# Value projection first in the prologue of a gated attention and dequantized FFN kernel, and its output weight stored by tiles

### What does this kernel compute?

```python
def attention(latents, context, Wq, Wk, Wv, Wo):       # 8 batches, D 512
    hidden = concatenate([context, latents], axis=1)   # 128 + 128 rows
    q = latents @ Wq.T      # 16 heads of 96
    k = hidden @ Wk.T       # 4 key/value heads of 96
    v = hidden @ Wv.T
    attn = softmax(q k / sqrt(96))      # 4 query heads share one k, v
    return (attn v) @ Wo.T
def ffn(x):                 # 4-bit weights, groups of 128, 1376 wide
    Wg, Wu, Wd = dequant(gate), dequant(up), dequant(down)
    return (silu(x @ Wg) * (x @ Wu)) @ Wd
x = x + tanh(g_xattn) * attention(layernorm(x), ctx_4096, ...)
x = x + tanh(g_ffn) * ffn(layernorm(x), ...)
```

### What was edited?

The prologue loads the first context tile and the value weight ahead of x, turns the value weight first, and starts with the value products of the context tiles; V2 runs pass by pass. All four value products of the first pair, and the layer norm of the second pair, move into the prologue, while the second unit's scores (S9, E9) move to its end. Between the later products stand two turns at most, and there are 18 identity turns where there were 38. Weight rows are now loaded with three adjacent rows to a partition, so key and query turns are written by heads, in two operations each. Each tile of the output weight is stored by itself. In every pair the attention product of unit 0 and the turn of unit 1's probabilities follow S2 directly; F0 marks where ScalarE and VectorE evacuate O0. In the last pair two norms of the FFN are applied by GpSimd. Buffers are placed anew to fit.

```diff
 PRO_STEPS = """
-    i10 l a k0 i6 H2 H3 H0 H1 k1 i8 z K0 k2 y Z q0 K1 q1 K2 q2 Q0.0 v0 Q0.1 v1 Q0.2 v2 q3 S8 q4 q5 Q1.0 E8 R8
-    q6 q7 Q1.1 q8 q9 S9 q10 q11 E9 o6 o7 o8 t Q1.2 o9 o10 o11 o0 o1 o2 o3 o4 o5""".split()
+    H2 i8 v0 v1 v2 i2 H3 l V2 a V3 k0 k1 H0 H1 k2 V0 q0 q1 z K0 q2 y q3 Z K1 q4 q5 K2 q6 q7 Q0.0 q8 o6 Q0.1 q9 o7 Q0.2 o8 q10
+    Q1.0 S8 q11 o9 E8 Q1.1 o10 o11 V1 R8 n o0 o1 b Q1.2 o2 o3 S9 o4 o5 t E9""".split()
 FIRST_STEPS = """
-    V0 V1 R1 L V2 V3 A
-    P0 Q2.0 S2 D0 O0 E2 R2 Q2.1
-    P1 Q2.2 S3 D1 O1 E3 Y0 R3
-    P2 Q3.0 Q3.1 S4 D2 O2 E4 Y1 R4
-    P3 Q3.2 H0 S5 D3 O3 E5 Y2 R5
-    P4 H1 H2 S6 H3 D4 O4 E6 Y3 R6
-    P5 Q0.0 Q0.1 S7 D5 O5 E7 Y4 R7 Q0.2
-    P6 K0 K1 D6 K2 O6 P7 Y5 S8 O7 E8 D7 Y6 Q1.0 Q1.1 Y7 R8 Q1.2 S9 E9""".split()
+    R1
+    P0 Q2.0 S2 E2 R2 O0 P1 F0 Q2.1
+    Q2.2 S3 D0 O1 E3 Y0 R3
+    P2 Q3.0 Q3.1 S4 D1 O2 E4 Y1 R4
+    P3 Q3.2 H0 S5 D2 O3 E5 Y2 R5
+    P4 H1 H2 S6 H3 D3 O4 E6 Y3 R6
+    P5 Q0.0 Q0.1 S7 D4 O5 E7 Y4 R7 Q0.2
+    P6 K0 D5 K1 K2 D6 O6 P7 Y5 S8 O7 E8 D7 Y6 Q1.0 Q1.1 Y7 R8 Q1.2 S9 E9""".split()
 PAIR_STEPS = """
-    V0 D0 V1 R1 L V2 A V3
-    P0 Q2.0 S2 O0 E2 R2 Q2.1
-    P1 Q2.2 S3 D1 O1 E3 Y0 R3
+    L V0 R1 D0 V1 A V2 V3
+    P0 Q2.0 S2 E2 R2 O0 P1 F0 Q2.1
+    Q2.2 S3 D1 O1 E3 Y0 R3
     P2 Q3.0 Q3.1 S4 D2 O2 E4 Y1 R4
     P3 Q3.2 H0 S5 D3 O3 E5 Y2 R5
     P4 H1 H2 S6 H3 D4 O4 E6 Y3 R6
     P5 Q0.0 Q0.1 S7 D5 O5 E7 Y4 R7 Q0.2
     P6 K0 K1 D6 K2 O6 P7 Y5 S8 O7 E8 D7 Y6 Q1.0 Q1.1 Y7 R8 Q1.2 S9 E9""".split()
 LAST_STEPS = """
-    V0 V1 R1 V2 N0 V3 N1
-    P0 Q2.0 S2 D0 O0 E2 R2 Q2.1
-    P1 Q2.2 S3 D1 O1 E3 Y0 R3 W0 T0
-    P2 Q3.0 Q3.1 Q3.2 S4 D2 O2 E4 Y1 R4
-    P3 X0 X1 S5 T1 O3 E5 Y2 R5 X2 X3
-    P4 S6 g0 O4 E6 Y3 R6 W1
-    P5 S7 u0 O5 E7 R7 Y4
+    V0 N0 R1 V1 D0 V2 N1 V3
+    P0 Q2.0 S2 E2 R2 O0 P1 F0 Q2.1
+    Q2.2 S3 D1 O1 E3 Y0 R3 W0 T0
+    P2 Q3.0 Q3.1 Q3.2 S4 D2 O2 E4 Y1 R4 T1
+    P3 X0 X1 S5 O3 E5 Y2 R5 X2 X3
+    P4 S6 E6 R6 g0 O4 Y3 W1
+    P5 S7 E7 R7 u0 O5 Y4
     P6 N2 g1 O6 Y5 W2 P7 T2 u1 h0 O7 w0 m0 Y6 X4 G h1 w1 X5 Y7 U m1 W3""".split()
-WARM_UP = 14
+WARM_UP = 8
...
+        def by_head(bank):
+
+            return bank.rearrange("p (c b i) -> p c b i", c=DC, b=GROUP)
+
+        def heads_cols(wT, part, group, t):
+
+            at = group * QT * P
+            return wT[:, part, :, at:at + QT * P].rearrange("p c (b n) -> p c b n", b=QT)[:, :, :, t * TAIL:(t + 1) * TAIL]
+
+        def tail_cols(wT, part, group, t):
+
+            at = group * QT * P + t * P + HD
+            return wT[:, part, :, at:at + TAIL]
+
+        def v_part(part, m):
+
+            return v_sb[:, part, m].rearrange("p (n t) -> p t n", t=QT)
+
...
 
         @block.sync
         def _(sp):
-            def load_wk(j):
-                sp.dma_start(wk_raw[0:HD, j], Wk[j * HD:(j + 1) * HD]).then_inc(wk_in[j], 16)
-                sp.dma_start(wk_raw[HD:P, j], Wk[QT * HD + j * TAIL:QT * HD + (j + 1) * TAIL]).then_inc(wk_in[j], 16)
-
+            sp.dma_start(xin[:, 2], ctx[0]).then_inc(ctx_first, 16)
+            sp.dma_start(wv_raw[:], Wv.rearrange("(p t) d -> p t d", t=QT)).then_inc(wv_in, 16)
+            sp.dma_start(xin[:, 3], ctx[1]).then_inc(ctx_in, 16)
             for m in range(2):
                 sp.dma_start(xin[:, m], x[m]).then_inc(x_first[m], 16)
-            load_wk(0)
-            sp.dma_start(xin[:, 2], ctx[0]).then_inc(ctx_first, 16)
-            sp.dma_start(xin[:, 3], ctx[1]).then_inc(ctx_in, 16)
-            load_wk(1)
-            load_wk(2)
+            sp.dma_start(wk_raw[:], Wk.rearrange("(p t) d -> p t d", t=QT)).then_inc(wk_in, 16)
             sp.wait_ge(gi_chain, 1)
             sp.dma_start(gidx_i[0:DC], gate[3].rearrange("(c p) -> c p", p=P)).then_inc(small_in, 16)
...
             for kv in range(KV):
-                rows, dst = Wq[kv * GROUP * HD:(kv + 1) * GROUP * HD], wq_raw[:, kv * QT:(kv + 1) * QT]
-                sp.dma_start(dst[0:HD], rows[0:QT * HD].rearrange("(j p) d -> p j d", p=HD)).then_inc(wq_in[kv], 16)
-                sp.dma_start(dst[HD:P], rows[QT * HD:].rearrange("(j p) d -> p j d", p=TAIL)).then_inc(wq_in[kv], 16)
-                if kv == 0:
-                    sp.dma_start(wv_raw[:], Wv.rearrange("(j p) d -> p j d", p=P)).then_inc(wv_in, 16)
+                rows = Wq[kv * GROUP * HD:(kv + 1) * GROUP * HD]
+                sp.dma_start(wq_raw[:, kv * QT:(kv + 1) * QT], rows.rearrange("(p t) d -> p t d", t=QT)).then_inc(wq_in[kv], 16)
+            sp.dma_start(wo_raw[:], Wo.rearrange("(b p) e -> p b e", p=P)).then_inc(wo_in, 16)
             for m, name in enumerate(("gate", "up")):
                 sp.dma_start(table_gu[m, :, 0, :], quant[name][1].rearrange("g (b n) -> (g b) n", b=ZB)).then_inc(table_out, 16)
             sp.dma_start(table_d[:, 0, :], down[1]).then_inc(table_out, 16)
-            sp.dma_start(wo_raw[:], Wo.rearrange("(b p) e -> p b e", p=P)).then_inc(wo_in, 16)
             sp.dma_start(gates[:, 0:1], bass.AP(g_xattn.tensor, 0, [[0, P], [1, 1]])).then_inc(gates_in, 16)
             sp.dma_start(gates[:, 1:2], bass.AP(g_ffn.tensor, 0, [[0, P], [1, 1]])).then_inc(gates_in, 16)
...
-            def store_wo(kv, done):
-                sp.wait_ge(ring_free, pro.done(f"o{kv * QT + QT - 1}"))
-                sp.dma_start(wo_scratch[kv], woT[kv % 2][:].bitcast(F32)).then_inc(done, 16)
-
+            def store_wo(job):
+                kv, j = int(job[1:]) // QT, int(job[1:]) % QT
+                sp.wait_ge(ring_free, pro.done(job))
+                done = wo_stored[kv * QT + j - 2 * QT] if kv >= 2 else wo_there[kv]
+                sp.dma_start(wo_scratch[kv, :, j], woT[kv % 2][:, j].bitcast(F32)).then_inc(done, 16)
+
+            wo_jobs = [job for job in pro.jobs if job[0] == "o"]
...
 
+            for job in wo_jobs[:-2]:
+                store_wo(job)
+            sp.wait_ge(ring_full, pro.done(wo_jobs[-1]))
             raw_block(0)
             raw_block(1)
-            for kv, stored in ((2, wo_stored[0]), (3, wo_stored[1]), (0, wo_there[0]), (1, wo_there[1])):
-                store_wo(kv, stored)
+            for job in wo_jobs[-2:]:
+                store_wo(job)
...
 
+            def ffn_apply(k):
+                pool.wait_ge(f_rstd, k + 1)
+                for m in range(2):
+                    rows, col = x1n[:, 2 * k + m], 2 * k + m
+                    op = nc.gpsimd.tensor_scalar(rows, rows, mv[:, col, 0:1], rstd[:, col:col + 1], ALU.subtract, ALU.mult)
+                op.then_inc(f_ln, 1)
+
...
                 op.then_inc(normed, 1)
+
+            def apply_norm(i_next):
+
+                pool.wait_ge(ln_rstd, i_next + 1)
+                for m in range(2):
+                    nc.gpsimd.tensor_scalar(xin[:, m], xin[:, m], mv[:, m, 0:1], rstd[:, m:m + 1], ALU.subtract, ALU.mult).then_inc(ln_done[m], 1)
 
             def gather(g):
...
                         rescale(g)
-                    elif step == "L":
-                        ln_power(i + 2)
+                    elif step in ("L", "n"):
+                        ln_power(i + 2 + (step == "n"))
+                    elif step == "b":
+                        apply_norm(1)
                     elif step[0] == "N":
                         ffn_power(n)
+                    elif step in ("T0", "T1"):
+                        ffn_apply(n)
 
             follow(-1)
+            pool.wait_ge(table_out, 16 * 6)
+            pool.wait_ge(ring_full, Ring(-1).done("o5"))
             gather(0)
             for i in range(PAIRS):
                 follow(i)
...
                     elif job[0] == "o":
                         kv, j = int(job[1:]) // QT, int(job[1:]) % QT
-                        if kv < 2 and j == 0:
-                            act.wait_ge(wo_stored[kv], 16)
+                        if kv < 2:
+                            act.wait_ge(wo_stored[kv * QT + j], 16)
                         high(done, bank, woT[kv % 2][:, j, HIGH])
                     elif job[0] == "O":
...
                         nc.scalar.activation(oT[0:HD, b, HIGH], o[:, 0:QT], ACT.Copy).then_inc(ring_high, 1)
-                    elif job[0] in "kvq":
-                        dst, t = {"k": wkT, "v": wvT, "q": wqT}[job[0]], int(job[1:])
-                        high(done, bank, dst[:, HIGH, :, t * P:(t + 1) * P], shape=by_chunk)
+                    elif job[0] == "v":
+                        high(done, bank, wvT[:, HIGH, :, int(job[1:]) * P:(int(job[1:]) + 1) * P], shape=by_chunk)
+                    elif job[0] in "kq":
+                        wT, (g, t) = wkT if job[0] == "k" else wqT, divmod(int(job[1:]), QT)
+                        act.wait_ge(ring_full, done)
+                        tile = by_head(ring_bank(bank))
+                        nc.scalar.activation(tail_cols(wT, HIGH, g, t), tile[:, :, QT], ACT.Copy)
+                        nc.scalar.activation(heads_cols(wT, HIGH, g, t), tile[:, :, 0:QT], ACT.Copy).then_inc(ring_high, 1)
...
                 for step in steps:
```

(94 more changed lines are left out.)

### What did one profiled run look like?

How to read it: one execution, slowest core, us unless ns; L and a number is a source line. 1 busy time by engine, 2 the same in 40 slices (tenths; PEclk the granted TensorE clock), 3 DMA queues, 4 the chain that set the end, 5 groups by cost and what they waited for, 6 DMA issues and landing times.

```text
span 551.2 us, 8459 instructions
## 1 busy us (share of the span) xinstructions
PE 537.7 (98%) x3111; PEld 468.7 (85%) x3111; DVE 356.9 (65%) x701; ACT 265.3 (48%) x712; POOL 136.8 (25%) x199
## 2 busy tenths in 40 slices
PE   8988999999999999999999999999999999999997
PEld 7887988889988889988889988788888878888885
DVE  5775799977689977689967699678443422221122
ACT  3565477653477653477653587466343221111110
POOL 1001365533355533355432362310000000000000
PEclk9999999999999999999999999999999999999999
DMA  8996738886848776846745964422733102100001
GB/s 227 271 325 260 304 129 240 282 238 218 301 154 251 267 244 204 260 157 212 230 153 166 324 223 141 140 79 68 220 114 106 33 1 99 55 0 1 0 1 76
DMA packets 42454, 93.30 MB, mean 169 GB/s; under 512 B 4840, under 2 KB 15098, under 8 KB 41902
## 3 DMA queue, kind: packets, MB, share of 16 engines
q1 hardware_dynamic: 32510, 53.83, 30.2%
q10 hardware_dynamic: 6048, 22.02, 12.6%
q0 software_dynamic: 3856, 16.91, 9.2%
HBM read 73.75 MB, written 19.07 MB: 168 GB/s over the span
## 4 chain that ended last, share of the span: by engine, by line
PE 82%; DVE 8%; ACT 5%; DMA 2%; issue 1%; POOL 1%; SPq 0%; ACTq 0%; DVEq 0%
PE ps_ring L1081 19%; PE ps_ring L1052 12%; PE ps_ring L1189 11%; PE ps_scores L1052 10%; PE ps_ring L1176 8%; PE ps_scores L1156 6%; PE ps_pt L1229 5%; PE ps_ring L1229 5%; PE ps_pt L1164 4%; ACT probs L672 3%; DMA wo_scratch<-woT 1%; PE ps_ring L1135 1%; DVE pT L966 1%; DMA xin<-in_ctx_dram 1%; DVE q3T L778 1%
## 5 line engine op out<-in xcount | busy, mean ns | idle before, releaser
L542 POOL TENSOR_SCALAR probs<-probs,rsums 128x256 f32<-128x256 f32 x128 | 61.2, 493 | 97.7 <-DVE rsums L921 62.2
L1081 PE MATMUL ps_ring<-hT,wqT 128*128 128x256 f32 x576 | 76.9, 286 | 0.1
L1081 PEld LDWEIGHTS ps_ring<-hT,wqT 128*128 128x128 f32 x576 | 72.1, 191 | 1.9 <-DVE kT L777 0.6
L1189 PE MATMUL ps_ring<-woT,oT 128*128 128x512 f32 x288 | 71.3, 392 | 0.0
L1052 PE MATMUL ps_ring<-x2T,wgu 128*128 128x512 f32 (+1 forms) x288 | 68.0, 390 | 0.1
L563 POOL TENSOR_TENSOR dq_q<-dq_q,dq_t 128x688 f32<-128x688 f32 (+2 forms) x27 | 40.9, 1514 | 102.4 <-DVE dq_q L838 102.4
L1189 PEld LDWEIGHTS ps_ring<-woT,oT 128*128 128x128 f32 x288 | 53.6, 188 | 12.0
L1052 PEld LDWEIGHTS ps_ring<-x2T,wgu 128*128 128x128 f32 (+1 forms) x288 | 53.1, 186 | 11.9 <-DVE x2T L844 0.2
L672 ACT ACTIVATE probs<-ps_scores,negmax 128x256 f32<-128x256 f32 x128 | 58.4, 468 | 6.6 <-DVE negmax L916 6.4
L1052 PE MATMUL ps_scores<-x2T,wgu 128*128 128x512 f32 (+1 forms) x240 | 56.4, 390 | 0.0
L1052 PEld LDWEIGHTS ps_scores<-x2T,wgu 128*128 128x128 f32 (+1 forms) x240 | 44.3, 185 | 10.0
(11 more groups left out here) (117 smaller groups left out, 923.1 us busy)
## 6 DMA issues: line engine op xcount, KB each, us to landing
woT<-wo_scratch ACTq DMA_DIRECT2D x42, 512.0 KB, 4.9
wo_scratch<-woT SPq DMA_DIRECT2D x4, 1536.0 KB, 6.2
wgu_scratch<-dq_q SPq DMA_DIRECT2D x16, 344.0 KB, 3.7
st_gu<-wgu_scratch SPq DMA_DIRECT2D x20, 256.0 KB, 4.3
wo_raw<-in_L_xattn_Wo_dram SPq DMA_DIRECT2D x1, 3072.0 KB, 19.3
dq_q<-_L_ffn_gate_qweight_dram SPq DMA_DIRECT2D x8, 344.0 KB, 4.3
dq_q<-in_L_ffn_up_qweight_dram SPq DMA_DIRECT2D x8, 344.0 KB, 5.5
dq_q<-_L_ffn_down_qweight_dram SPq DMA_DIRECT2D x10, 256.0 KB, 3.4
```

The costliest lines, as they stand in the source:

```text
L542: op = nc.gpsimd.tensor_scalar(probs[:, u % 2, h], probs[:, u % 2, h], rsums[:, u % 2, h:h + 1], 1.0, ALU.mult, ALU.mult)
L1081: op = nc.tensor.matmul(dst, stationary(a, c), moving(b, c), start=(c == 0 and n == 0), stop=(c == DC - 1 and n == len(PASSES) - 1))
L1189: op = nc.tensor.matmul(bank, oT[:, u % 2, pa, j], woT[u // 2 % 2][:, j, pb], start=(j == 0 and n == 0), stop=(j == QT - 1 and n == len(PA ...
```

### How fast was the old version?

| | before |
|---|---|
| median of three runs | 552.88 us (552.57 to 553.58) |
| profiled execution: its own time, its span | 552.96 us, 551.2 us |
| TensorE (PE) busy | 537.7 us, 98% |
| weight loads (PEld) | 468.7 us, 85% |
| VectorE (DVE) | 356.9 us, 65% |
| ScalarE (ACT) | 265.3 us, 48% |
| GpSimd (POOL) | 136.8 us, 25% |
| chain that ended last | PE 82%, DVE 8%, ACT 5%, DMA 2% |

### Did it help?

The kernel needs nearly the same time, 0.48% less.

| | before | changed |
|---|---|---|
| median, six runs each | 553.4 us (552.57 to 554.45) | 550.51 us (550.35 to 551.6) |
| ratio, with its 95% interval | 1 | 0.9952 (0.9942 to 0.9963) |
| profiled execution: its own time, its span | 552.96 us, 551.2 us | 551.6 us, 549.8 us |

The changed kernel is 2.9 us faster. Its profiled execution is the slowest of its six and that of before lies under its median, so the two traces show only 1.4 of those 2.9 us. First the busy times and the chain that ended last, from the page of the changed kernel.

A forecast was written before the change was run, and what follows sets the result against it. TensorE, busy 98% of the span, was taken to bound the kernel, so only idle time and identity turns could be given back. The sum 2.3 + 2 + 1 + 0.8 - 1.5 = 4.6 us gave 548.3 us, range 545.5 to 551.5.

The forecast's parts named there:

- The store's wait: Prologue: TensorE's 2.26 us wait at 52.39 us for a woT tile goes, with tiles stored singly and turned earlier; 2.3 us.
- The first product: Prologue start: the value product, needing no layer norm, starts near 9.5 us instead of 11.58 us; 2 us of work comes forward.
- The remaining prologue terms: Prologue: perhaps 1 us of other idle time between 20 and 60 us goes; double evacuations and late exponentials cost 1.5 us.
- the prologue's limit: Strongest opposing case: VectorE limits the shorter prologue, the last exponentials stall units 2 and 3, and time is about 554 us.
- VectorE and ScalarE have slack later, and the last pair's norms on GpSimd should be free: After the prologue: both engines were taken to have slack, and the last pair's norms on GpSimd to cost nothing.
- The pairs' reordered start: In the pairs: the attention product's six waits on pT, 2.4 us in all, shrink by about 0.8 us.

### Why was the prediction right in its sign and too high in its gain?

**The outcome and its main cause.** The change took the kernel from 553.4 us to 550.51 us; 548.3 us had been predicted, with a range of 545.5 to 551.5 us. The time comes from the prologue: the first turn of probabilities, ahead of which both kernels have done the same work but for 20 identity turns, starts at 57.59 us where it started at 62.83 us, 5.24 us earlier (3.76 us less idle time of TensorE, 1.48 us less busy time). The first pair gives 2.06 us of this lead back, the two middle pairs win 0.97 us, and the last pair loses 3.52 us: its lead falls from 4.15 us at the value products to 0.63 us 45 us later. The last pair's new list is what kept the gain low. With the list of before put back there alone (and its FFN norms on VectorE) the kernel took 548.56 us, 0.9906 of the kernel before (0.9891 to 0.9921) where the change has 0.9952 (0.9942 to 0.9963). That the time lies inside the range owes something to luck, since a loss that had been put at nothing cost about as much as the whole change gained.

**The store's wait (2.3 us): right.** The prediction took the 2.26 us wait of TensorE for a woT buffer as gone, since tiles are stored one by one and earlier. With whole stores put back into the changed kernel ScalarE waited 3.12 us for a store, and TensorE waited 1.73 us for the exponentials behind it instead of 0.51 us. The median was 552.3 us, ratio 0.9969 (0.9955 to 0.9983), so the times alone do not part the two kernels; the traces do. The turns' new places count as well: with tile-wise stores but the twelve turns in a row behind the last exponentials the kernel took 558.19 us, an upper bound, since that order also moved those exponentials.

**The first product (2 us): right.** It was put near 9.5 us, and starts at 9.37 us where it started at 11.58 us.

**The remaining prologue terms: near, once the first pair is counted.** One microsecond of other waits was to go, and 1.5 us to come back for double evacuations and late exponentials, so that the prologue was put at 3.8 us net. At the first turn of probabilities the lead is 5.24 us, but the late exponentials cost only behind it. The scores of unit 2 wait 0.51 us for them, the attention product waits twice for pT in the first pair (0.24 and 0.66 us, before once, 0.45 us), and at the second pair's value products 3.18 us are left. Of the first pair's 2.06 us, 0.96 us are idle time of TensorE and 0.3 us are the output projection's slower matmuls (below); the reason of the rest stays open. VectorE did not become the prologue's limit: TensorE's idle time from 20 to 60 us fell from 5.17 to 0.87 us.

**"VectorE and ScalarE have slack later, and the last pair's norms on GpSimd should be free": this is the step that failed.** It named no row of that pair, and put the new list there at nothing. In the changed kernel VectorE is busy 30.24 of the 34 us from 302 to 336 us, and the pair takes 45.67 us from the value products to the scores at 343 us, before 42.15 us, and with the old list 42.59 us. Two places of the new list show in the traces. First, it unpacks a block of FFN weights (D0) between the value products; VectorE's two operations for it take 1.26 us, and a 128x2 operation that took 0.17 us before takes 1.71 us, ending with GpSimd's rescaling of the same block. The attention product of unit 0 then waits 1.36 us for pT, where it waited for nothing. Up to the first turn of x1n, the FFN's normalised rows, the pair is 1.50 us slower than before. Second, a norm of the FFN stands one line earlier in the list, and the stretch from the first to the second turn of x1n takes 8.72 us, before 6.70 us, and with the old list 6.62 us. Neither move was tested by itself.

The Trainium skill, page "SBUF — State Buffer", section "SBUF: two separate sides", says that VectorE and GpSimd share one pair of ports as a lock, "not a bandwidth split": of a GpSimd operation and a VectorE operation of certain kinds, the one that starts first holds it for the whole instruction while the other waits. The trace agrees in part: 0.17 us became 1.71 us, and both operations end within 0.04 us of each other. But VectorE's began 0.36 us ahead of the rescaling, while GpSimd was still on an indirect transfer (307.22 us, 1.09 us long), so what held it at first is not shown.

**The norms on GpSimd** take 4.14 us for a pair of tiles, and TensorE waits 1.80 us for the second pair. Yet with the norms back on VectorE and the list kept, the kernel took 551.79 us, no better. There VectorE's two operations, 1.13 us, stood ahead of the pT that the attention product waits for, and 1.50 us of waiting for pT stood where the 1.80 us had been. In the old list pT comes first, and the norm follows behind it. A wait that ends last on one engine need not be the cause; here the trace points to the norm's place in the list. The Trainium skill, page "Perfetto Trace Analysis", section "Optimizing Scalar/DVE Operations", says of these two engines, which share an SBUF read port, "so offloading operations between those two might not help". The two times agree that it did not, though what the traces show behind it is the order of the list.

**The pairs' reordered start (0.8 us): right in the middle, wrong at the end.** The attention product's six waits for pT, 2.4 us in all, were to shrink. The three of the middle pairs (0.24, 0.44 and 0.43 us) are gone, but with those of the first and the last pair the changed kernel has 2.7 us in four. With the middle and last lists of before behind the new prologue the kernel took 551.14 us, and with the last list of before alone 548.56 us: the middle list is worth 2.6 us by these times and 2.2 us in the traces, more than was forecast, and the last list costs about 3 us in the last pair.

**A term that was missing: 1.2 us for where woT lies.** The new placement puts woT 16,512 bytes further, 128 beyond a multiple of 1,024, and its 288 matmuls take 396 ns each where they took 392. In the kernel before, 128 free bytes ahead of woT alone gave the same 396 ns and 554.72 us against 553.48 us (ratio 1.0021, 1.0012 to 1.003).

### What carries over to other kernels?

A lead at one place of a trace is not yet a gain: here the first pair gave back 2 of the prologue's 5 us, and the last pair 3.5 us. Read the slack of a stage from that stage: an engine at 65% of the span can be the one that ends every wait in the pair where work is added. When the last wait names a slow engine, find out what would end next before moving the work, and try the work at another place in the order. Keep GpSimd's SBUF work away from short VectorE operations that a chain hangs on. When buffers are placed anew, compare the mean time of the unchanged matmuls, since a shift of one tile can cost on every product.

### What did the runs show of the hardware that was not expected?

- A matmul's time depended on where its moving tile starts in SBUF: 128 bytes more ahead of woT turned 392 ns into 396 ns for 288 matmuls with 512 columns.
- A wait of TensorE can cost a second time. With the twelve turns in a row it was busy 0.93 us of the 4 us from 50 to 54 us, and from 54 to 56 us its granted clock was 0.50, the lower of its two levels (1.2 GHz). With whole stores put back it was busy 2.27 us of the 4 us from 60 to 64 us, and the clock was 0.50 from 64 to 66 us. In the kernel before it was busy 2.13 us of the 4 us from 48 to 52 us, 0.13 us of it from 50 to 52 us, and the clock stayed at 1.00; what decides it is not shown here.
- The second of the last pair's two VectorE operations on 128x2 elements took 1.71 to 1.72 us beside an indirect transfer's issue and an operation on 128x512 elements on GpSimd, in all four traces with the last pair's new list, and 0.17 us with the old list.
